# A causal-window attention layer on one core: each tile's weighted sums as one run on TensorE, with separate instruction orders for even and odd slots

**Trace summary.** The page is one execution under the profiler, slowest core; times in us unless marked ns, Lnnn a source line. Parts: engine busy times, 40 slices in busy tenths (PEclk is TensorE's granted clock), DMA queues, the critical chain, the costliest instruction groups (busy, mean ns, idle before and its releaser), DMA issues.

```text
span 746.1 us, 31463 instructions
## 1 busy us (share of the span) xinstructions
PE 688.1 (92%) x13076; PEld 584.3 (78%) x13076; DVE 492.1 (66%) x1043; ACT 498.8 (67%) x1061; POOL 458.4 (61%) x650
## 2 busy tenths in 40 slices
PE   4479999999999999999999999999999999999995
PEld 3367888788888888888888888888888888887773
DVE  4545666776666767677667766767776776676534
ACT  4347776777767677776667777676777776676651
POOL 7926555665665567566556756665675575556661
PEclk9869999999999999999999999999999999999998
DMA  4956767765776585776766757776766777667411
GB/s 138 120 86 103 115 115 117 127 113 109 118 128 126 106 125 106 120 120 123 124 117 122 117 111 113 127 130 106 124 108 127 116 120 125 120 97 116 78 39 36
DMA packets 94940, 83.73 MB, mean 112 GB/s; under 512 B 10416, under 2 KB 94800, under 8 KB 94800
## 3 DMA queue, kind: packets, MB, share of 16 engines
q1 hardware_dynamic: 93440, 80.42, 63.3%
q10 hardware_dynamic: 1360, 1.31, 0.5%
HBM read 18.22 MB, written 8.39 MB: 36 GB/s over the span
## 4 chain that ended last, share of the span: by engine, by line
PE 73%; DVE 13%; issue 5%; ACT 3%; DMA 2%; SPq 1%; POOL 1%; DVEq 0%; POOLq 0%; ACTq 0%
PE gc L839 18%; PE sc L973 16%; PE pv L993 14%; PE ga L839 10%; DVE nmax L688 5%; PE mx L930 4%; DVE k_lo L676 4%; PE mx L936 3%; PE ga L1004 3%; ACT k_hi L516 2%; PE gb L1016 2%; PE gb L1033 1%; SPq L283 1%; DMA q_stack<-q_hi 1%; PE gc L854 1%
## 5 line engine op out<-in xcount | busy, mean ns | idle before, releaser
L549 ACT ACTIVATE prob<-sc 128x512 f32<-128x512 f32 x448 | 265.4, 600 | 141.5 <-PE sc L973 137.6
L973 PE MATMUL sc<-q_stack,k_stack 128*128 128x256 f32 (+1 forms) x1024 | 227.9, 310 | 2.9 <-DMA k_stack<-k_hi 2.3
L688 DVE TENSOR_REDUCE nmax<-mx 128x6 f32<-128x960 f32 x189 | 196.3, 1039 | 45.9 <-PE mx L936 33.1
L973 PEld LDWEIGHTS sc<-q_stack,k_stack 128*128 128x128 f32 x1024 | 154.7, 190 | 42.2 <-issue 25.0
L433 POOL TENSOR_SCALAR ve<-mv 128x1 f32<-128x1 f32 x64 | 14.2, 222 | 234.1 <-DVE mv L780 234.1
L993 PE MATMUL pv<-prob,v_ones 128*32 128x128 f32 x3840 | 145.0, 277 | 0.3
L420 POOL TENSOR_SCALAR_AFFINE_SELECT prob<-prob 128x1024 f32<-128x1024 f32 x128 | 140.1, 1094 | 0.0
L417 POOL TENSOR_SCALAR_AFFINE_SELECT prob<-prob 128x1024 f32<-128x1024 f32 x112 | 122.7, 1095 | 13.6 <-ACT prob L549 13.6
L993 PEld LDWEIGHTS pv<-prob,v_ones 128*32 128x32 f32 x3840 | 93.4, 109 | 25.6 <-issue 0.8
L936 PE MATMUL mx<-k_max,q_stack 16*32 16x160 bf16 x4032 | 70.6, 229 | 0.0
L930 PE MATMUL mx<-edges,ident 32*32 32x192 bf16 (+1 forms) x1328 | 44.5, 244 | 21.0 <-DVE nmax L688 16.4
(11 more groups left out here) (149 smaller groups left out, 1409.3 us busy)
## 6 DMA issues: line engine op xcount, KB each, us to landing
q_stack<-q_hi SPq DMA_DIRECT2D x128, 128.0 KB, 3.7
k_stack<-k_hi SPq DMA_DIRECT2D x128, 128.0 KB
xs<-x SPq DMA_DIRECT2D x32, 256.0 KB, 4.8
q_stack<-q_lo SPq DMA_DIRECT2D x64, 128.0 KB
k_stack<-k_lo SPq DMA_DIRECT2D x64, 128.0 KB
...
```

Source lines behind the costliest of these rows:

```text
L549: a.activation(prob[:, own:nxt + 1:nxt - own, 2 * f:2 * f + 2, :], sc, ACT.Exp, scale=SCALE).then_inc(exp_done, 1)
L688: v.tensor_reduce(nmax[:, n % 2, :].rearrange("p (r h) -> p r h", r=C)[:, :, h0:h0 + m], banks[:, :, 0:WIN * m].rearrange("p r (h k) -> p ...
L973: last = mm(sc_bank[f % 2][:, 2 * P * j:2 * P * j + q], k_stack[:, h, ak:ak + P], q_stack[:, h % HB, P * t:P * t + q], start=True, stop=True)
```

**Old kernel.**

| | us |
|---|---|
| median of 3 runs (lowest, highest) | 752.73 (752.65, 755.59) |
| profiled execution, whole | 747.88 |
| its span | 746.1 |
| busy: PE, PEld | 688.1, 584.3 |
| busy: DVE, ACT, POOL | 492.1, 498.8, 458.4 |
| granted TensorE clock, mean | 0.984 |

**Task.**

```python
def _L0_attn_ref(x, Wq, bq, Wk, bk, Wv, bv, Wo, bo):
    q = (x @ Wq.T + bq).reshape(B, S, N_HEADS, D_K)   # k and v the same way
    scores = jnp.einsum('bqhd,bkhd->bhqk', q, k) * SCALE
    mask = (j <= i) & (j >= i - 128)
    scores = jnp.where(mask, scores, jnp.float32(-10000.0))
    attn = jax.nn.softmax(scores, axis=-1) + jnp.float32(1e-09)
    ctx = jnp.einsum('bhqk,bkhd->bqhd', attn, v).reshape(B, S, D_MODEL)
    return ctx @ Wo.T + bo
x = x + _L0_attn_ref(_layernorm(x), Wq, bq, Wk, bk, Wv, bv, Wo, bo)
x = x + jnp.einsum('bsi,oi->bso', _layernorm(x), jnp.sign(weight))
```

**Patch.** The constant that divided the weighted sums goes, and `prob_v(b, t)` makes all four sets of heads in one call after one wait for both masked halves. Each of ScalarE, VectorE and TensorE gets an `even_slot` and an `odd_slot` in place of one `slot`; the calls in them are those of before, in another order, and no instruction is added or dropped. On TensorE the first group of maxima stands alone, and the second group, the weighted sums and the third group follow one another. `turn_max` opens each slot. On GpSimd `rsqrt1` moves ahead of `sum_v`. SP's order is unchanged. The bodies that stood inline in the old slots are now small functions (`first_hi`, `second_hi`, `sums`, `first_lo`, `second_lo`, `finish`, `residual`, `stats2`) with their waits unchanged.

The constant:

```diff
-PV_GROUPS = ((0,), (1,), (2, 3))
```

GpSimd, in its `slot`:

```diff
+    if part["ln"]:
+        rsqrt1(*part["ln"])
     if part["k"]:
         sum_v(*part["k"])
     if part["op"] and t != 3:
         add_biases(*part["op"])
-    if part["ln"]:
-        rsqrt1(*part["ln"])
     if now:
         mask_probs(*now, 0)
```

ScalarE, the two new orders (the old one is in the print above):

```diff
+def even_slot(b, t):
     now, part = parts(b, t)
+    op, ff, k, pv = (part[n] for n in ("op", "ff", "k", "pv"))
+    if part["nm"]:
+        nmax_part(*part["nm"])
     if now:
         exp(b, t, 0)
         exp(b, t, 1)
+        exp(b, t, 2)
+    if ff:
+        second_hi(*ff)
+    if now:
+        exp(b, t, 3)
+    if k:
+        k_part(*k)
+    if now:
+        exp(b, t, 4)
+    if op:
+        first_hi(*op)
+    if now:
+        exp(b, t, 5)
+    if k:
+        k_16_part(*k)
+    if part["ln"]:
+        norm1(*part["ln"])
+    if now:
+        exp(b, t, 6)
+    if pv:
+        sums(*pv)
+    if now:
+        exp(b, t, 7)
+def odd_slot(b, t):
+    now, part = parts(b, t)
+    op, ff, tqv, pv = (part[n] for n in ("op", "ff", "tqv", "pv"))
     if part["nm"]:
         nmax_part(*part["nm"])
+    if tqv:
+        xt_part(*tqv)
+    if now:
+        exp(b, t, 0)
+    if ff:
+        second_hi(*ff)
+    if now:
+        exp(b, t, 1)
         exp(b, t, 2)
         exp(b, t, 3)
+    if tqv:
+        q_part(*tqv)
     if now:
         exp(b, t, 4)
         exp(b, t, 5)
         exp(b, t, 6)
+    if op:
+        first_hi(*op)
     if now:
         exp(b, t, 7)
+    if pv:
+        sums(*pv)
+    if tqv:
+        v_part(*tqv)
+def slot(b, t):
+    if t % 2:
+        odd_slot(b, t)
+    else:
+        even_slot(b, t)
 w_part("q")
 norm1(0, 0)
```

VectorE, the same:

```diff
+def even_slot(b, t):
     now, part = parts(b, t)
+    op, ff, k, mx = (part[n] for n in ("op", "ff", "k", "mx"))
     if part["ln"]:
         stats1(*part["ln"])
+    if op:
+        normalise(*op)
+    if ff:
+        second_lo(*ff)
+    if mx:
+        row_max(*mx, 0)
+    if ff:
+        finish(*ff)
+    if op:
+        first_lo(*op)
+    if mx:
+        row_max(*mx, 1)
+    if k:
+        k_part(*k)
+    if mx:
+        row_max(*mx, 2)
+    if op:
+        residual(*op)
+    if now and t == 2:
+        spread_bias(b)
+    if op:
+        stats2(*op)
+    if now and (b, t) == (0, 0):
+        centre_signs()
+def odd_slot(b, t):
+    now, part = parts(b, t)
+    op, ff, tqv, mx = (part[n] for n in ("op", "ff", "tqv", "mx"))
+    if tqv:
+        xt_part(*tqv)
+    if op:
+        normalise(*op)
+    if mx:
+        row_max(*mx, 0)
     if now and t == 3:
         bias_row(b)
+    if mx:
+        row_max(*mx, 1)
+    if ff:
+        second_lo(*ff)
+    if tqv:
+        q_part(*tqv)
+    if op:
+        first_lo(*op)
+    if ff:
+        finish(*ff)
+    if mx:
+        row_max(*mx, 2)
+    if op:
+        residual(*op)
+        stats2(*op)
+def slot(b, t):
+    if t % 2:
+        odd_slot(b, t)
+    else:
+        even_slot(b, t)
```

TensorE, the weighted sums and the two new orders:

```diff
-def prob_v(b, t, i):
-    n = TILES * b + t
-    if i == 0:
-        if n == 0:
-            pe.wait_ge(memset_done, 2)
-        pe.wait_ge(prob_masked, 2 * n + 1)
-        wait(pe, u_done, n)
-    if i == 2:
-        pe.wait_ge(prob_masked, 2 * n + 2)
-    for cg in PV_GROUPS[i]:
-        terms = [(t - 1, 2 + (n - 1) % 3), (t, n % 2)][0 if t > 0 else 1:]
+def prob_v(b, t):
+    n = TILES * b + t
+    if n == 0:
+        pe.wait_ge(memset_done, 2)
+    pe.wait_ge(prob_masked, 2 * n + 2)
+    wait(pe, u_done, n)
+    terms = [(t - 1, 2 + (n - 1) % 3), (t, n % 2)][0 if t > 0 else 1:]
+    for cg in range(4):
         for k, (tile, part) in enumerate(terms):
             for j in range(4):
                 h = 4 * cg + j
                 last = mm(pv_bank[32 * j:32 * (j + 1), P * cg:P * (cg + 1)], v_ones[:, tile, h, :], prob[:, part, h, :],
                           start=cg == 0 and k == 0, stop=cg == 3 and k == len(terms) - 1, skip_group_check=True)
-    if i == 2:
-        last.then_inc(pv_filled, 1)
+    last.then_inc(pv_filled, 1)
...
+def even_slot(b, t):
     now, part = parts(b, t)
+    op, ff, k, mx, pv = (part[n] for n in ("op", "ff", "k", "mx", "pv"))
+    if part["nm"]:
+        turn_max(*part["nm"])
     if now:
         scores(b, t, 0)
+        scores(b, t, 1)
+    if k:
+        k_proj(*k, 0)
+    if now:
+        scores(b, t, 2)
+    if ff:
+        turn_x2(*ff, part["nm"])
+    if now:
+        scores(b, t, 3)
+    if op:
+        turn_u(*op)
+    if k:
+        k_proj(*k, 1)
+    if now:
+        scores(b, t, 4)
     if mx:
         max_scores(*mx, 0)
     if ff:
+        second_layer(*ff, op)
+    if op:
+        turn_c(*op)
+    if now:
+        scores(b, t, 5)
+        scores(b, t, 6)
     if mx:
         max_scores(*mx, 1)
     if pv:
+        prob_v(*pv)
+    if mx:
+        max_scores(*mx, 2)
+    if op:
+        out_proj(*op)
+    if now and (b, t) == (0, 0):
+        sum_signs()
+    if now and t == 2:
+        sum_bias(b)
+    if now:
+        scores(b, t, 7)
+def odd_slot(b, t):
+    now, part = parts(b, t)
+    op, ff, tqv, mx, pv = (part[n] for n in ("op", "ff", "tqv", "mx", "pv"))
+    if part["nm"]:
+        turn_max(*part["nm"])
+    if now:
+        scores(b, t, 0)
+    if tqv:
+        t1(*tqv)
+    if op:
+        turn_u(*op)
+    if ff:
+        turn_x2(*ff, part["nm"])
+    if now:
+        scores(b, t, 1)
+    if mx:
+        max_scores(*mx, 0)
+    if now:
+        scores(b, t, 2)
+    if tqv:
+        q_proj(*tqv, 0)
+    if now:
+        scores(b, t, 3)
+    if tqv:
+        q_proj(*tqv, 1)
     if now:
         scores(b, t, 4)
     if now and t == 3:
+        bias_proj(b)
+    if now:
+        scores(b, t, 5)
+    if mx:
+        max_scores(*mx, 1)
+    if pv:
+        prob_v(*pv)
+    if mx:
+        max_scores(*mx, 2)
+    if now:
+        scores(b, t, 6)
+    if op:
+        turn_c(*op)
+    if now:
+        scores(b, t, 7)
+    if now and t == 3:
         pe.wait_ge(brow_done, b + 1)
     if ff:
         second_layer(*ff, op)
     if tqv:
+        v_proj(*tqv, 0)
+        v_proj(*tqv, 1)
     if op:
         out_proj(*op)
+def slot(b, t):
+    if t % 2:
+        odd_slot(b, t)
+    else:
+        even_slot(b, t)
```

177 lines of the change are left out of this document (53 added, 124 removed).

**After the run.** New time over old: 0.9635, so faster.

| | before | changed |
|---|---|---|
| median, us (measured together) | 754.16 | 728.13 (723.52 to 735.1) |
| ratio | | 0.9635, 95% interval 0.9578 to 0.9692 |
| profiled execution, its span | 747.88, 746.1 | 729.17, 727.4 |
| granted TensorE clock, mean | 0.984 | 0.975 |

The ratio is that of the means without the run of 735.1, which counts as a slow one (mean clock 0.966); the median is over all four. Measured a second time beside the later experiments, the changed kernel had a median of 730.34 us, ratio 0.971 (0.9664 to 0.9756). So it is faster, by 2.9 to 3.7%, and inside the range, but well short of the forecast of 709.7.

A forecast was written before the change was run, and what follows sets the result against it. TensorE's own list was taken to set the time in the steady part. Savings of 25.8 and 27 us less 9.8 of new waits made 43.0, from 752.73 to 709.7 us (period 81.0), range 692 to 738.

The forecast's parts named there:

- Part 1, borders: On TensorE, fewer changes of shape between maxima, weighted sums and scores: 0.47 us saved a slot, 25.8 us in all.
- Rival 2: On TensorE, sums into maxima pay for both going in and coming out: 14.4 us instead of 25.8, 721.1; chance 0.08.
- the walk of the slot: Both new slots stepped through on TensorE at traced pitches: even slot ends at 9.04 us, odd slot at 10.76.
- Part 2, waits that go: TensorE's waits for VectorE's reduction, for `cx` in the bias projection and smaller ones go: 3.7 us a period, 27 us.
- Part 3, waits that come: New waits between engines, such as scores 2 for e0 and q after `spread_bias`: 1.3 us a period, 9.8 us.
- e0: ScalarE's exponential 0, ending 2.2 us into the odd slot; scores 2 need it at 2.11: 0.13 us an odd slot.
- SP's order is unchanged ... so I take nothing: On SP, copies to `k_max` leave 4.2 us before the next odd slot's first maxima; no cost counted.
- a chain through VectorE whose steps stay the same: The tail after the last scores keeps its steps; nothing was counted there.
- rival 1: Thin hand-over margins between engines break, a slot loses 0.5 us: 30 us instead of 9.8, 729.9; chance 0.14.
- Rival 4: The round from sums through GpSimd's masks to the next sums closes, costing 54 us: slower, 763.7; chance 0.07.
- Rival 3: TensorE isn't freed; waits move from reductions to scores and copies, eating 53 us: 752 to 753; chance 0.05.

The follow-up runs named there:

- three-run experiment: The new orders of all engines, but with the weighted sums in three runs, one behind each group of maxima, against the changed kernel; 766.7 us, ratio 1.021 to before.

**Why the prediction was right or wrong.**

- **What bounds it**: right. TensorE's list sets the time, and what was read on it came out.
- **Part 1, borders**: right, size too. The border that no row of before showed, from sums into maxima, costs the 0.14 that was taken: 1.88 us of run against 1.86. Rival 2 is out. The three-run experiment gives 0.14 for one end of a run again. What the walk of the slot gave, 9.04 for an even one and 10.76 for an odd one, is 8.94 and 10.81 at the shortest at t = 6 and 7; over all kinds the shortest are 9.22 and 10.91 in the mean, as the walk left out `sum_bias` and the work of single slots. The Trainium skill, in "TensorE: Matmul & The Clock Gate", Part 2, puts the drain at 128 cycles, 0.05 us at 2.4 GHz as an estimate from that page; the rows have more than twice that, 0.14, at the end of a run of sums.
- **Part 2, waits that go**: right in kind, and a little too large. The 0.63 ahead of the third group was counted four times a period, but at t = 2 `sum_bias` filled it (10.01 to 9.94 with the sums in one run alone); and 4 × 0.63 + 0.5 + 0.6 is 3.6, not 3.7. The reduction's wait is at the start-up's level, the bias projection's is gone, and the experiments show both sides of it: with sums apart the wait for the reduction is 0.78 in a slot, and without the new orders a long run alone uncovers `cx` (7.1 us) and `t_lo` (16.1).
- **Part 3, waits that come**: this is the step that failed. It put 9.8 us on all new waits. 80.5 us a period at the shortest is what the sum promised (81.0), with the waits it named near their sizes: `spread_bias` 0.37 where 0.5 was taken, and e0 no visible wait. But 18.0 us of stalls came on top in slots 5 to 56 that aren't the same from period to period, and a walk of one period can't hold them. 10.6 are stalls at the borders of instruction blocks, which the prediction didn't consider. The rest is mostly SP's list. "SP's order is unchanged ... so I take nothing" was wrong in two places: the copy of maxima comes late for the first scores of odd slots (4.6 us, and 0.44 at t = 4 in every batch), and the first maxima of t = 7 wait for stacked q or `k_max` (2.5; that two of three such waits went with an earlier `k_16` speaks for `k_max`, without settling it). The order on SP was unchanged, but its start was not. The list of an even slot begins at the residual sum of the slot before, which was 1.0 us ahead of the slot's first scores and is now 0.6 us behind them, and the slot itself is 1 us shorter. The walk had this number (an odd slot's output at 10.04 of 10.76, and the residual sum behind it) and used it for GpSimd and TensorE alone, not for SP.
- **The start**: until slot 5 the forecast was 2.9 and the profile has -0.4. Most of this is clock: 10.2 us of half clock between slot 0 and slot 4 against 3.4 before are 6.8 × 0.36 = 2.4 us. At equal clock the order gains 1.4 us until slot 4, not quite the forecast. A comparison of two single profiled executions can be off by this much, either way.
- **The end**: "a chain through VectorE whose steps stay the same" was wrong by some 4 us. The chain of the changed kernel takes in whole runs of sums, and once the round through GpSimd's masks. Of the 4 us about 1.5 come with the one long run alone; the rest comes with the new orders, and how isn't shown.
- **Slots 57 to 60**: 0.8 us saved where 2.9 was forecast. No run was made for this; it stays open.
- **The rivals**: rival 1 named 729.9, and 728.13 was measured, but for another reason. That the number fits is luck. Its rows are small: scores wait 2.6 and 1.2 us for the two kinds of exponentials in the whole span, and the second group waits 0.06 to 0.16 us for the first reduction at t = 1. Rival 4 isn't there in the steady part: sums wait for GpSimd's masks once, 0.68 us in slot 63, at the end of a round of the 4.2 us that the walk had. Rival 3 is out, as the period fell by 3 us.
- **The sum again** with what was measured: 43.0 forecast, less 14.9 in the steady part, 3.3 at the start, 2.1 in slots 57 to 60, 4.2 at the end, is 18.5 of the 18.7 saved between the two profiled executions. By the medians 20 to 26 were saved.
